# Attention maxima in wide and tail banks, with another order of the heads and one gather per head

**Trace summary.** How to read it: one execution, slowest core, us unless ns; L and a number is a source line. 1 busy time by engine, 2 the same in 40 slices (tenths; PEclk the granted TensorE clock), 3 DMA queues, 4 the chain that set the end, 5 groups by cost and what they waited for, 6 DMA issues and landing times.

```text
span 392.9 us, 12245 instructions
## 1 busy us (share of the span) xinstructions
PE 368.0 (94%) x4646; PEld 192.6 (49%) x4646; DVE 322.2 (82%) x549; ACT 270.4 (69%) x537; POOL 65.7 (17%) x82
## 2 busy tenths in 40 slices
PE   0999899999999999999999999999999999998896
PEld 0755466766655444444444444444454444542275
DVE  5879689997759888888878888889898888884666
ACT  2724567564438878787877878888788888888910
POOL 5004534331000113031230303300000000000000
PEclk9999999999999999999999999999999999999999
DMA  8999555855112213031230312212112022075726
GB/s 255 405 398 198 140 157 181 243 166 155 43 66 59 57 47 88 15 97 42 63 81 20 100 28 73 70 31 73 36 40 61 14 71 56 21 181 104 127 54 214
DMA packets 30921, 42.53 MB, mean 108 GB/s; under 512 B 10725, under 2 KB 25701, under 8 KB 30049
## 3 DMA queue, kind: packets, MB, share of 16 engines
q1 hardware_dynamic: 29000, 36.71, 32.8%
q0 software_dynamic: 1872, 5.11, 5.2%
HBM read 27.75 MB, written 13.67 MB: 105 GB/s over the span
## 4 chain that ended last, share of the span: by engine, by line
PE 80%; DVE 7%; DMA 6%; issue 3%; ACT 2%; SPq 1%; DVEq 0%; ACTq 0%; POOLq 0%
PE ps L735 19%; PE ps L713 17%; PE ps L653 17%; PE ps L601 7%; PE ps L614 5%; PE ps L772 4%; DVE mx L1025 3%; PE ps L528 2%; DMA softmax_sums<-o_st 2%; DMA o_st<-sorted_rows,token_of 2%; PE ps L639 2%; DMA x_sb<-x_in 1%; PE ps L587 1%; PE ps L504 1%; PE ps L626 1%
## 5 line engine op out<-in xcount | busy, mean ns | idle before, releaser
L1025 DVE TENSOR_REDUCE mx<-ps 128x1 f32<-128x717 f32 x232 | 198.6, 899 | 30.4 <-PE ps L653 29.7
L735 PE MATMUL ps<-q_op,k_op 98*32 98x512 bf16 (+1 forms) x1472 | 129.0, 381 | 3.2 <-DMA q_op<-neg_row 0.8
L1307 ACT ACTIVATE probs<-ps 128x512 f32<-128x512 f32 x192 | 103.2, 598 | 18.8 <-PE ps L735 17.0
L653 PE MATMUL ps<-k_op,q_op 96*32 96x512 bf16 (+1 forms) x1856 | 111.1, 315 | 0.3 <-DVE mx L1025 0.3
L653 PEld LDWEIGHTS ps<-k_op,q_op 96*32 96x32 bf16 x1856 | 50.8, 96 | 56.1 <-issue 25.5
L735 PEld LDWEIGHTS ps<-q_op,k_op 98*32 98x32 bf16 (+1 forms) x1472 | 42.2, 95 | 65.5 <-ACT probs L1307 14.6
L713 PE MATMUL ps<-probs,v_op 128*32 128x512 f32 x384 | 50.6, 595 | 0.2 <-ACT o_st L1298 0.2
L1307 ACT ACTIVATE dn<-ps 77x512 f32<-77x512 f32 x64 | 34.8, 597 | 10.4 <-PE ps L735 10.4
L457 POOL COPY v_op<-v_all 128x192 f32<-128x192 f32 x16 | 7.1, 448 | 202.6 <-PE ps L713 202.6
L1307 ACT ACTIVATE gu<-ps 128x512 f32<-128x512 f32 x64 | 34.5, 598 | 9.1 <-PE ps L735 9.1
L1307 ACT ACTIVATE wqk<-ps 128x512 f32<-128x512 f32 x64 | 33.5, 598 | 8.1 <-PE ps L735 8.1
(11 more groups left out here) (127 smaller groups left out, 363.9 us busy)
## 6 DMA issues: line engine op xcount, KB each, us to landing
q_parts<-parts SPq DMA_DIRECT2D x12, 256.0 KB
sorted_results<-ys SPq DMA_DIRECT2D x23, 128.0 KB
q_op<-q_parts SPq DMA_DIRECT2D x15, 192.0 KB
gu<-gu_in SPq DMA_DIRECT2D x1, 2816.0 KB, 15.5
tab<-tab_in SPq DMA_DIRECT2D x1, 2048.0 KB, 11.6
sorted_rows<-xn SPq DMA_DIRECT2D x4, 512.0 KB, 6.5
out<-x_sb SPq DMA_DIRECT2D x8, 256.0 KB, 2.4
q_op<-q_parts SPq DMA_DIRECT2D x15, 128.0 KB
```

Of the source, the lines that this page charges most:

```text
L653: ins = pe.matmul(ps[r:r + CW, at + c0:at + c0 + n], q_op[slot][0:KR, P * t + r:P * t + r + CW], k_op[slot][0:KR, c0:c0 + n], start=True, ...
L735: ins = pe.matmul(bank(4 + u % RING)[r:r + w, :], k_op[k][:, c0 + r:c0 + r + w], q_op[k][:, QB * b:QB * b + QB], start=True, stop=True)
L1025: dve.tensor_reduce(mx[:, slot, t:t + 1], ps[:, at:at + NK], AX.X, ALU.max).then_inc(max_reduced, 1)
L1307: act.activation(prob[c][0:rows, QB * b:QB * b + QB], bank(4 + u % RING)[0:rows, :], ACT.Exp, scale=SCALE).then_inc(exp_done, 1)
```

**Starting point.**

- median of 3 runs: 393.91 us (393.88 to 396.02)
- profiled execution, its time: 394.78 us
- its span in the trace: 392.9 us
- TensorE matmuls busy: 368.0 us, 94%
- VectorE busy: 322.2 us, 82%
- ScalarE busy: 270.4 us, 69%
- GpSimd busy: 65.7 us, 17%
- chain that ended last: TensorE 80%, VectorE 7%, DMA 6%

**Task.**

```python
xn = _layernorm(x)
# attention, per head of 16: q, k rotated (rope), 2048 positions
pos = np.arange(s)
cam = (pos < start_budget) | (pos >= s - recent_budget)     # 205 + 512 keys
scores = jnp.where(cam, einsum('bhqd,bhkd->bhqk', q, k) * scale, neg)
out = einsum('bhqk,bhkd->bhqd', softmax(scores), v) @ Wo.T + bo
# experts: every token by its top expert, scaled with that expert's weight
top_vals, top_idx = jax.lax.top_k(xn @ router_w.T, 2)
expert, weight = top_idx[:, 0], softmax(top_vals)[:, 0]
out_e = einsum('eti,ehi->eth', silu(gate) * up, down_w)      # row of its expert, times weight
x = x + attention + experts
```

**Modification.** The maximum of a tile is taken in two parts. Its first 512 columns of keys go to one of two banks (a wide tile, M); the 205 others of two neighbouring tiles lie together in a third bank (a tail, N), and VectorE reduces both tails in one instruction. A join takes the larger of both parts for all 16 tiles of a head, ahead of the negation. The order string is another one; the turn of the maxima is a letter of its own (T), and head 14 has its own string. Each head gathers one tile of expert results behind its copy of V, from head 0 to head 14, and one more is gathered at the end (before: two per head in heads 3 to 10). The copy of the output of the head before comes one exponential earlier. In the list of SyncE, the loads of the first eight heads' outputs stand behind the step of head 14.

```diff
-ORDER = ("MSMSSSMP" + "MSMSSSMP" + "SMMSSP" + "SMSMSSSMP" + "MSMSSSMP" + "SMMSSSP")
+NWIDE = 512
+NTAIL = NK - NWIDE
+ORDER = ("SMSMSNSMP" + "MNSSMSMP" + "NSSMSMNSP" + "SMMSSNSP" + "TMSSMNSSMSMP" + "SNSMSMSNP")
+ORDER_14 = ("SMSMSNSMP" + "MNSSMSMP" + "NSSMSMNSP" + "SSTSSP" + "SSSSP" + "SSSSSP")
...
+        mx_tail = sb("mx_tail", [P, RING, NT])
...
+        def wide_count(h, t):
+            return h * NT + (t - len(EARLY_TILES))
+
+        def tail_count(h, pair):
+            return h * (NT // 2) + (pair - len(EARLY_TILES) // 2)
...
+            head_step(14, 2, load=False)
             load_attn(0, HEADS // 2, attn_in[0])
-            head_step(14, 2, load=False)
...
-            for h in range(RING, HEADS):
-                pool.wait_ge(pv_done, (h - 2) * NCH)
-                copy_v(h, h % RING)
-                for t in range(2 * (h - RING), min(2 * (h - RING) + 2, NT)):
-                    gather_result(t)
+            for h in range(HEADS - 1):
+                pool.wait_ge(pv_done, (h + 1) * NCH)
+                if h + RING < HEADS:
+                    copy_v(h + RING, h % RING)
+                gather_result(h)
+            gather_result(NT - 1)
...
-            def max_tile(h, t, slot):
-
-                pe.wait_ge(max_reduced, h * NT + t - 1)
-                at = 1024 * (t % 2)
-                if t == 3:
-                    pe.wait_ge(neg_copied, h)
-                if t == 1:
-                    turn_neg(h - 1, (slot - 1) % RING)
-                for c0, n in ((0, 512), (512, NK - 512)):
+            def max_wide(h, t, slot):
+
+                if wide_count(h, t) >= 2:
+                    pe.wait_ge(wide_reduced, wide_count(h, t) - 1)
+                for r in range(0, P, CW):
+                    ins = pe.matmul(bank(t % 2)[r:r + CW, :], q_op[slot][0:KR, P * t + r:P * t + r + CW],
+                                    k_op[slot][0:KR, 0:NWIDE], start=True, stop=True)
+                ins.then_inc(wide_scored, 1)
+
+            def max_tail(h, pair, slot):
+
+                if tail_count(h, pair) >= 1:
+                    pe.wait_ge(tail_reduced, tail_count(h, pair))
+                for n in range(2):
+                    t = 2 * pair + n
                     for r in range(0, P, CW):
-                        ins = pe.matmul(ps[r:r + CW, at + c0:at + c0 + n],
+                        ins = pe.matmul(bank(2)[r:r + CW, NTAIL * n:NTAIL * n + NTAIL],
                                         q_op[slot][0:KR, P * t + r:P * t + r + CW],
-                                        k_op[slot][0:KR, c0:c0 + n], start=True, stop=True)
-                ins.then_inc(max_scored, 1)
+                                        k_op[slot][0:KR, NWIDE:NK], start=True, stop=True)
+                ins.then_inc(tail_scored, 1)
...
-            def reduce_tile(h, t, slot):
-                dve.wait_ge(max_scored, h * NT + t + 1)
-                at = 1024 * (t % 2)
-                dve.tensor_reduce(mx[:, slot, t:t + 1], ps[:, at:at + NK], AX.X, ALU.max
-                                  ).then_inc(max_reduced, 1)
+            def reduce_pair(h, pair, slot):
+                for t in (2 * pair, 2 * pair + 1):
+                    dve.wait_ge(wide_scored, wide_count(h, t) + 1)
+                    dve.tensor_reduce(mx[:, slot, t:t + 1], bank(t % 2)[:, 0:NWIDE], AX.X, ALU.max
+                                      ).then_inc(wide_reduced, 1)
+                dve.wait_ge(tail_scored, tail_count(h, pair) + 1)
+                dve.tensor_reduce(mx_tail[:, slot, 2 * pair:2 * pair + 2],
+                                  bank(2)[:, 0:2 * NTAIL].rearrange("p (t n) -> p t n", t=2), AX.X, ALU.max
+                                  ).then_inc(tail_reduced, 1)
+
+            def join(h, slot):
+                dve.wait_ge(wide_reduced, wide_count(h, NT))
+                dve.wait_ge(tail_reduced, tail_count(h, NT // 2))
+                dve.tensor_tensor(mx[:, slot, :], mx[:, slot, :], mx_tail[:, slot, :], ALU.max
+                                  ).then_inc(max_joined, 1)
+                dve.wait_ge(max_joined, h)
...
                 if rest_of_next:
-                    for t in range(NT // 2, NT):
-                        reduce_tile(h + 1, t, (k + 1) % RING)
+                    for pair in range(NT // 4, NT // 2):
+                        reduce_pair(h + 1, pair, (k + 1) % RING)
+                    join(h + 1, (k + 1) % RING)
                     negate(h + 1, (k + 1) % RING)
                 if start_after:
-                    for t in range(2):
-                        reduce_tile(h + 2, t, (k + 2) % RING)
+                    reduce_pair(h + 2, 0, (k + 2) % RING)
...
-                    if u == NQB and not first:
+                    if u == NQB - 1 and not first:
                         copy_o(h - 1, (k - 1) % RING)
```

More of the change, by code:

```diff
@@ L59 @@
 LOADS = 6 * 16
-ORDER = ("MSMSSSMP" + "MSMSSSMP" + "SMMSSP" + "SMSMSSSMP" + "MSMSSSMP" + "SMMSSSP")
-assert (ORDER.count("S"), ORDER.count("M"), ORDER.count("P")) == (UNITS, NT, NCH)
+NWIDE = 512
+NTAIL = NK - NWIDE
+ORDER = ("SMSMSNSMP" + "MNSSMSMP" + "NSSMSMNSP" + "SMMSSNSP" + "TMSSMNSSMSMP" + "SNSMSMSNP")
+ORDER_14 = ("SMSMSNSMP" + "MNSSMSMP" + "NSSMSMNSP" + "SSTSSP" + "SSSSP" + "SSSSSP")
+assert (ORDER.count("S"), ORDER.count("M"), ORDER.count("N"), ORDER.count("P")) == (UNITS, NT, NT // 2, NCH)
+assert [ORDER_14.count(c) for c in "SMNTP"] == [UNITS, NT // 2, NT // 4, 1, NCH]
 ROUNDS = (HEADS - 4) // RING
@@ L223, in layer @@
         max_scored, max_reduced = sem("max_scored"), sem("max_reduced")
+        wide_scored, wide_reduced, tail_scored, tail_reduced, max_joined = (
+            sem(n) for n in ("wide_scored", "wide_reduced", "tail_scored", "tail_reduced", "max_joined"))
         neg_hi, neg_ready, neg_turned, neg_copied, neg_loaded = (
@@ L718, in head_step @@
             def head_step(h, k, first=False, rest_of_next=True, start_after=True):
-                u = j = p = 0
-                for what in ORDER:
+                u = j = pair = p = 0
+                for what in ORDER if start_after or not rest_of_next else ORDER_14:
                     if what == "S":
@@ L740, in head_step @@
                         if j < NT // 2 and rest_of_next:
-                            max_tile(h + 1, NT // 2 + j, (k + 1) % RING)
+                            max_wide(h + 1, NT // 2 + j, (k + 1) % RING)
                         if j >= NT // 2 and start_after:
@@ L744, in head_step @@
                                 pe.wait_ge(qk_loaded, (h + 3) * LOADS)
-                            max_tile(h + 2, j - NT // 2, (k + 2) % RING)
-                        if j == NT // 2 + 1 and rest_of_next and not start_after:
-                            pe.wait_ge(max_reduced, (h + 2) * NT)
+                            max_wide(h + 2, j - NT // 2, (k + 2) % RING)
+                        j += 1
+                    elif what == "N":
+                        if pair < NT // 4 and rest_of_next:
+                            max_tail(h + 1, NT // 4 + pair, (k + 1) % RING)
+                        if pair >= NT // 4 and start_after:
+                            max_tail(h + 2, pair - NT // 4, (k + 2) % RING)
+                        pair += 1
+                    elif what == "T":
+                        if rest_of_next:
                             turn_neg(h + 1, (k + 1) % RING)
-                        j += 1
                     else:
@@ L827, in _ @@
             step(dve.memset(tiles_upto[:], 0.0))
+            step(dve.memset(mx_tail[:], -3.0e38))
             moments(0)
@@ L1020, in early_reduce_tile @@
                                   ).then_inc(max_reduced, 1)
-            def reduce_tile(h, t, slot):
-                dve.wait_ge(max_scored, h * NT + t + 1)
-                at = 1024 * (t % 2)
-                dve.tensor_reduce(mx[:, slot, t:t + 1], ps[:, at:at + NK], AX.X, ALU.max
-                                  ).then_inc(max_reduced, 1)
+            def reduce_pair(h, pair, slot):
[13 more added lines that the diff above has]
+                dve.wait_ge(max_joined, h)
             def negate(h, slot):
-                dve.wait_ge(max_reduced, (h + 1) * NT)
                 dve.tensor_scalar(neg[:, slot, 0:NT], mx[:, slot, :], -1.0, None, ALU.mult
@@ L1051, in expert_step @@
                 if before == NT - 1:
+                    dve.wait_ge(max_reduced, NT)
                     negate(0, 0)
@@ L1126, in head_step @@
                 if start_after:
-                    for t in range(2, NT // 2):
-                        reduce_tile(h + 2, t, (k + 2) % RING)
+                    for pair in range(1, NT // 4):
+                        reduce_pair(h + 2, pair, (k + 2) % RING)
                 if not (isinstance(h, int) and h == 0):
```

**Effect.** The edit cost 1.2% of the run time.

The changed kernel takes 399.4 us (median of 10 runs, 397.39 to 403.09) against 394.27 us before (10 runs): 1.0124 times as long, with an interval of 1.008 to 1.0168. I had forecast 387 us.

A forecast was written before the change was run, and what follows sets the result against it. The prediction took TensorE to set the pace in the head loop. From 393.9 us it took 8.4 for the closed hole and added 1.5 for new waits, the end's terms cancelling: 387 us, range 380.5 to 394.5.

The forecast's parts named there:

- The end: the hole of 0.81 us ahead of head 15 goes: End: the early bias load removes the 0.81 us hole at 360.60; later adding delays the last inversions 0.7 us; these cancel.
- The loads behind the step of head 14 only free the load of head 15's biases: End: head 15's bias load goes ahead of the large loads, removing the 0.81 us hole at 360.60.
- The hole ahead of the turn of the maxima: Head loop: TensorE's wait for the negations should close, 13 heads × 0.65 = 8.4 us gained.
- VectorE pays 1.3 us per head for the split reduces: Head loop: split reduces cost 1.3 us per head, the join about 0.2; both fit in 2.1 us of idle time.
- The forecast rival: Head loop: VectorE, with one tail bank, sets the pace; 11 us lost, 405 us; chance of over 1% slower 0.16.
- New waits take back 1.5 us of 8.4: Head loop: VectorE's idle time barely holds its extra work, so 1.5 us of the 8.4 gained go to new waits.
- The spread of the gathers over more heads is off the path: Head loop: gathering expert results over more heads was said to be off the path; no term in the sum.

**Why the prediction was wrong.**

The main cause of the slowdown is the place of the last two gathers of expert results. They are issued only when head 14 is done. VectorE works through its list in order: it must have the gathered rows before it adds the results, and it adds before it inverts the last softmax sums, for which half of the output projection waits. With the loads of outputs and reciprocals in their old place, these late gathers alone cost 8.9 us (397.7 us with them, 388.8 us with the old gathers). With the same loads and the last gather issued when head 12 is done, the kernel took 389.9 us. The second cause is the move of the first eight heads' loads behind the step of head 14: with the old gathers it costs 6.6 us (395.5 against 388.8 us). Both stand ahead of the same last inversions, so they don't add: together they cost 10.6 us (399.4 against 388.8). What is left of the change, that is banks, order and the earlier copy, is a gain: 388.8 us, 0.9874 of the kernel before. These three were not tried apart.

Point by point:

- *The end: the hole of 0.81 us ahead of head 15 goes, the late gathers cost about 0.7 us, and these cancel.* This is the step that failed. The hole did go, but the late gathers cost 8.9 us, not 0.7. The prediction only had the adding start later; it had no term for the time that a gather takes to land. That was 3.7 us in the median of all 16 gathers, but 11.7 and 11.95 us for the last two: 14 loads of reciprocals and two large loads of outputs had just been issued. With only the second burst of loads near them, the last gather still took 8.40 us. The adding began at 370.38 instead of 362.24, and the last reciprocal at 379.22 instead of 376.29, though the last PV had begun 7.1 us earlier.
- *The loads behind the step of head 14 only free the load of head 15's biases (the negated maxima, which a DMA puts beside its queries).* Wrong: the price was left out. The two bursts of loads were 15.6 us apart (345.89 and 361.44) and now follow each other (349.63 and 353.80). The six loads of the second burst landed in 15.2 us in the median instead of 6.9 (12.0 us with the gathers alone put back). For the 8 KB of sums of head 14, issued behind them at 357.92, SyncE waited until 372.49. The gain was small: with the loads in their old place, TensorE waited for the biases of head 15 for 1.08 us with the late gathers, 0.69 us with the last gather behind head 12, and not at all with the old gathers (one trace each).
- *The hole ahead of the turn of the maxima, where TensorE waits for the negations, closes: about 0.65 us in each of 13 heads.* It closed, but the sum was wrong; the row that I read shows 0.48 us of idle time. In the kernel before, TensorE waited 4.1 us for the negations in 12 heads, 0.5 us in each of the eight that gather two tiles and none in the others. One gather per head, put alone into that kernel, closed it too. Banks and order shorten a head that has no such wait by another 0.5 us (15.97 to 15.48 us); TensorE's busy time fills such a head in both kernels, and the cause of this gain was not found. In head 14, which has an order of its own, the turn still waits 0.52 us.
- *VectorE pays 1.3 us per head for the split reduces, and its 2.1 us of idle time holds them.* Right. The 688 ns taken for a reduce of 512 columns were read from an addition of that width; the reduce itself took 685 ns, and one of 410 took 576. The busy time for all of them rose from 198.6 to 217.7 us, and the idle time ahead of them fell from 30.4 to 12.5 us. From 717 to 512 columns the time falls by 1.04 ns a column (899 and 685 ns). This agrees with what the Trainium skill, "VectorE: DVE Perf Modes", says in "The perf-mode tier table": a tensor_reduce has only the 1× rate. The forecast rival, that VectorE with one tail bank sets the pace, did not come about.
- *New waits take back 1.5 us of 8.4, so that the loop gains 6.9 us.* The last PV began 7.1 us earlier, but that is in part luck: the gain holds what the gathers gave (next point), and the new waits were other ones. TensorE stood 4.1 us in all for loads of keys (five waits between 136 and 330 us), and four heads took 16.4 to 17 us.
- *The spread of the gathers over more heads is off the path.* Wrong. One gather per head put alone into the kernel before cut the same 12 heads from 196.4 to 191.9 us. Banks and order with the old gathers gave 191.6 us. The two gains hardly add, since both close the same wait: with both it is 190.8 us.

The profile's windows of the changed kernel (stretch, us, busy us of PE, PEld, DVE, ACT, POOL, granted clock, DMA share, GB/s) show the transfers and the price behind them:

```profile
360.00:372.00 12.00, 10.83 (x104) 4.83 (x96) 4.12 (x9) 6.97 (x14) 0.05 (x1) 1.00 0.97 165
372.00:385.00 13.00, 5.54 (x17) 4.14 (x16) 10.97 (x20) 0.58 (x1) 0.00 (x0) 0.86 0.16 37
385.30:388.00 2.70, 2.66 (x6) 2.18 (x7) 2.28 (x4) 0.00 (x0) 0.00 (x0) 0.50 0.06 14
391.00:394.00 3.00, 2.90 (x14) 2.21 (x12) 2.31 (x5) 0.00 (x0) 0.00 (x0) 1.00 0.92 299
```

From 360 to 372 us the DMA engines are 97% busy; the last gather, issued by GpSimd, lands in the middle of SyncE's loads. The Trainium skill, "DMA: Bandwidth & Descriptors", section "Issuing engines are not separate DMA queues", says that DMAs of all issuing engines run on the same 16 engines and interleave; the 11.95 us against 3.7 agree with it.

The last term is the clock. TensorE was idle for 5.83 us ahead of 385.34. It then ran at a granted clock of 0.50, which is 1.2 GHz of 2.4, until about 388 us, with 6 matmuls in 2.7 us, and was back at 1.00 from 391 us on, with 14 in 3 us. These 32 matmuls of the projection took 8.56 us. Before, 64 took 14.03 us without an idle gap ahead of them, or 7.0 for 32: about 1.5 us of the loss.

**What to carry to other kernels.**

A transfer that is hidden in the middle of a kernel isn't hidden at its end: ask who needs it last, what stands behind that consumer in its engine's order, and what else is on the DMA engines when it is issued. Price a late DMA from issue to landing at the load of that moment, not by its median. Before two independent changes are judged as one, put each back alone and both together: here the losses overlap, so undoing either left the kernel no faster than it was, and undoing both made it 1.3% faster. And before a wait is multiplied by the number of heads, look whether it stands in each of them: here it stood in 8 of 12, those with two gathers.

Not tried: to leave the gathers late and let VectorE invert the last sums before it adds.

**What was not expected of the hardware.**

A second gather slows a head of the old order: with two a head took 16.48 us, with one 15.95 and with none 15.97, though GpSimd is idle most of the time. The half microsecond is TensorE's wait for VectorE's negations, which only the heads with two gathers have. In one of these, VectorE's reduce at 238.66 began after 0.91 us of idle time, while GpSimd issued its second gather (237.28 to 238.24); in a head without gathers, the same reduce (287.09) began after 0.52 us. What holds VectorE there was not tried. Nor was it tried why some heads of the changed kernel wait for their keys and others don't.

A small store pays for what was issued ahead of it: the 8 KB of sums took 11.06 us to land behind the two bursts of loads in the kernel with the old gathers. With the loads in their old place too, only the second burst stood ahead, and SyncE's next load, which waits for the sums, came 6.7 us after them (358.81 to 365.52). Whether the store's own queue or the shared DMA engines hold it was not tried.
